# A gated attention and mixture-of-experts layer: part of a matrix series moved from VectorE to TensorE, plain first-layer products, and a new order

## The diff under test

The scaled sum of powers in each group of the polynomial is no longer made by `series_term` on VectorE. ScalarE makes scaled identities (`diag`), TensorE multiplies them with the powers and adds the join product into the same PSUM sum, and `exp_join` on VectorE adds the identity. The joined result of a middle group goes to a buffer of its own instead of `tm[:, i]`. For the first tile, experts 0 to 3 use one plain float32 product per half from `w1f` and `xn`; so `w1h` and `w1l` are made for experts 4 to 7 first and 0 to 3 later. Warm-up products are added, among them `warm_on`, and the order of instructions on all four engines is new (its full lists are cut here).

```diff
-W1_PARTS = E
+PLAIN = 4
...
-        poly = sb("poly", [P, GROUPS, NROT, P])
+        poly = sb("poly", [P, 2, NROT, P])
+        diag = sb("diag", [P, GROUPS, GROUP - 1, P])
...
+            def series_scales(i):
+                act.wait_ge(s_first, 16)
+                unit = COEFF[GROUP * min(i + 1, GROUPS - 1)]
+                for k in range(1, GROUP):
+                    ins = a.activation(diag[:, i, k - 1, :], ident[:, :], ACT.Copy, scale=COEFF[GROUP * i + k] / unit)
+                ins.then_inc(s_diag, 1)
...
             def weights_high(i):
-                part = slice(i * E // W1_PARTS, (i + 1) * E // W1_PARTS)
+                part = (i + PLAIN) % E
...
             def weights_low(i):
-                part = slice(i * E // W1_PARTS, (i + 1) * E // W1_PARTS)
+                part = (i + PLAIN) % E
...
-            def series_term(i, k):
...
-                v.scalar_tensor_tensor(out=poly[:, i], in0=power, scalar=COEFF[GROUP * i + k] / COEFF[GROUP * i],
-                                       in1=start if k == 1 else poly[:, i], op0=ALU.mult, op1=ALU.add
-                                       ).then_inc(s_poly[i], 1)
             def exp_join(i):      
-                dve.wait_ge(s_exp_ps, NROT * (SERIES - 1 - i))
-                dve.wait_ge(s_poly[i], GROUP - 1)
-                v.scalar_tensor_tensor(out=tm[:, i], in0=product, scalar=scale, in1=poly[:, i], ...)
+                last = i == GROUPS - 1
+                dve.wait_ge(s_first, 16)
+                if last:
+                    dve.wait_ge(s_series_ps, 1)
+                else:
+                    dve.wait_ge(s_exp_ps, NROT * (SERIES - 1 - i))
+                v.scalar_tensor_tensor(out=tm[:, 0] if i == 0 else poly[:, i - 1], in0=product,
+                                       scalar=1.0 if last else COEFF[GROUP * (i + 1)] / COEFF[GROUP * i],
+                                       in1=ident[:, :].unsqueeze(1).broadcast_to([P, NROT, P]),
+                                       op0=ALU.mult, op1=ALU.add).then_inc(s_poly if last else s_exp_t, 1)
...
+            def series(i):
+                pe.wait_ge(s_gens, 16)
+                pe.wait_ge(s_exp_t, 2 + (i == 0))
+                pe.wait_ge(s_diag, GROUPS - i)
+                pe.wait_ge(s_d, 1)
+                pe.wait_ge(s_sc, 2 * TILES)
+                after(pe, s_poly, 1 if i < GROUPS - 1 else 0)
+                for k, power in enumerate((ga, tm[:, 0], tm[:, 1])):
+                    ins = m.matmul(pa[:, 2, 0:NROT * P], diag[:, i, k, :], power.rearrange("p r n -> p (r n)"),
+                                   start=(k == 0), stop=(i == GROUPS - 1 and k == GROUP - 2))
+                if i == GROUPS - 1:
+                    ins.then_inc(s_series_ps, 1)
             def exp_join(i, r):
...
-                m.matmul(pa[:, 2, P * r:P * r + P], um[:, 0, r, :], poly[:, 2, r, :] if i == 1 else tm[:, 1, r, :],
-                         start=True, stop=True).then_inc(s_exp_ps, 1)
+                m.matmul(pa[:, 2, P * r:P * r + P], um[:, 0, r, :], poly[:, i, r, :],
+                         start=False, stop=(r == NROT - 1)).then_inc(s_exp_ps, 1)
...
+            def warm_on(products):
+                pe.wait_ge(s_sc, 2 * TILES)
+                for _ in range(products):
+                    m.matmul(pa[:, 1, 0:P], warm[:, :], warm[:, :], start=True, stop=True)
...
             def hidden(t, e, f):
+                par, plain = t % 2, t == 0 and e < PLAIN
...
+                if plain:
+                    m.matmul(bank, w1f[:, e, cols], xn[:, par, :], start=True, stop=True).then_inc(s_h_ps, 1)
+                    return
                 m.matmul(bank, w1l[:, e, cols], xnh[:, par, :], start=True, stop=False)
                 m.matmul(bank, w1h[:, e, cols], xnl[:, par, :], start=False, stop=False)
                 m.matmul(bank, w1h[:, e, cols], xnh[:, par, :], start=False, stop=True).then_inc(s_h_ps, 1)
...
+            warm_on(2)
+            series(2)
+            warm_on(1)
             least_normalizer(1)
-            causal(1)
+            warm_on(2)
+            causal(2)
+            exponents(1)
             norm_t(0)
-            each(exp_join, 1)
-            exponents(1)
-            causal(2)
-            logits(0)
             exponents(2)
             causal(3)
+            warm_on(1)
+            values(1)
+            logits(0)
+            hidden(0, 0, 0)
             exponents(3)
-            values(1)
-            hidden(0, 0, 0)
             hidden(0, 0, 1)
-            each(exp_join, 0)
+            series(1)
+            each(exp_join, 1)
             hidden(0, 1, 0)
             hidden(0, 1, 1)
+            series(0)
+            each(exp_join, 0)
             output(0, 0)
```

More of the change, by code:

```diff
@@ L280, in build @@
         s_exp_u = sem("s_exp_u")
-        s_poly = [sem(f"s_poly{i}") for i in range(GROUPS)]
+        s_poly = sem("s_poly")
+        s_diag = sem("s_diag")
+        s_series_ps = sem("s_series_ps")
         s_rot_ps = sem("s_rot_ps")
@@ L544, in _ @@
             base_sum(0)
+            head_rstd(1)
             expert_shares(0)
             expert_weights(0)
-            head_rstd(1)
             normed_heads(1)
+            empty_rows()
             residual(1)
             norm_rstd(1)
+            norm_low(1)
             base_scale(1)
             gate_abel(0)
-            norm_low(1)
+            expert_shares(1)
             base_sum(1)
-            expert_shares(1)
             expert_weights(1)
+            abel_sum(0)
             head_rstd(2)
@@ L564, in _ @@
             abel_sum(1)
+            gate_abel(1)
             norm_low(2)
@@ L755, in _ @@
             query_log()
-            causal_mask()
             query_rstd_later()
             gate_rows_of(0)
+            series_scales(2)
+            exp_transposed(0)
             exp_power(0)
-            exp_transposed(0)
+            decay(0)
             least_normalizer(0)
-            decay(0)
             transposed(1)
+            series_scales(1)
             transposed(2)
+            series_scales(0)
             exp_power(1)
@@ L771, in _ @@
             scores_out(1, 1)
+            transposed(3)
             head_squares(0)
+            scores_out(2, 0)
+            scores_out(2, 1)
             head_log(0)
             head_rstd(0)
-            scores_out(2, 0)
-            scores_out(2, 1)
+            scores_out(3, 0)
+            scores_out(3, 1)
+            weights_high(2)
             gate_size(1)
@@ L779, in _ @@
             softplus(1)
-            scores_out(3, 0)
-            scores_out(3, 1)
-            weights_high(2)
+            weights_high(3)
             norm_log(0)
+            weights_high(4)
+            gate_rows_of(1)
+            least_normalizer(1)
             norm_rstd(0)
-            gate_rows_of(1)
-            weights_high(3)
+            gate_rows_of(2)
+            weights_high(5)
+            gate_rows_of(3)
+            decay(1)
             norm_t(0)
[L788 to L791, removed]
             decay(2)
-            weights_high(4)
+            weights_high(6)
             decay(3)
@@ L796, in _ @@
             gelu(0, 0, 1)
-            route(0)
-            weights_high(5)
-            weights_high(6)
             gelu(0, 1, 0)
-            gelu(0, 1, 1)
             head_squares(1)
             weights_high(7)
+            gelu(0, 1, 1)
+            route(0)
             gelu(0, 2, 0)
             gelu(0, 2, 1)
+            square_transposed(0)
+            weights_t(0)
             gelu(0, 3, 0)
             gelu(0, 3, 1)
+            gelu(0, 4, 0)
+            square_transposed(1)
+            gelu(0, 4, 1)
+            norm_t(1)
             gelu_abel(0)
[L809 to L813, removed]
+            square_transposed(2)
             gelu(0, 5, 0)
             gelu(0, 5, 1)
-            norm_t(1)
             gelu(0, 6, 0)
-            square_transposed(2)
             gelu(0, 6, 1)
@@ L836, in _ @@
             gelu(1, 4, 0)
+            sums_t(0)
+            gelu_abel(1)
             gelu(1, 4, 1)
             gelu(1, 5, 0)
+            weights_t(1)
             norm_t(2)
-            weights_t(1)
             gelu(1, 5, 1)
@@ L1294, in _ @@
             query_stats(0)
+            folded()
+            head_picks(1)
+            pair_picks(0)
             query_moments(0)
-            folded()
-            pair_picks(1)
+            tile_picks(0)
+            head_picks(0)
+            chunk_picks(0)
             query_variance(0)
-            pair_picks(0)
-            head_picks(1)
+            query_norm(0)
             gate_weights()
-            head_picks(0)
-            query_norm(0)
-            tile_picks(0)
+            query_stats(1)
+            gate_bias(0)
+            query_moments(1)
             query_stats(3)
-            gate_bias(0)
             query_stats(2)
+            query_moments(3)
             query_moments(2)
[L1309 to L1312, removed]
             log_gates(0)
@@ L1347, in _ @@
```

(170 more changed lines are left out.)

107 lines of the change are left out of this document (26 added, 81 removed).

## What the kernel has to compute

```python
x = x + mlstm(layernorm(x), ctx, ctx)          # 4 heads, chunks of 64 tokens, gates, decay matrix
xn = layernorm(x) * ln_gamma + ln_beta
abel_out = gelu(xn @ abel_w + abel_b)
w_dense = softmax of the top 2 of (xn @ moe_gate_w + moe_gate_b), spread over 8 experts
h = gelu(einsum('bsd,edh->ebsh', xn, ew1) + eb1)
moe_out = einsum over e of (h @ ew2 + eb2) * w_dense
for i in range(3):
    moe_out = moe_out @ expm(gens[i])           # gens[i] is 128 x 128, antisymmetric
gate = sigmoid(concat(abel_out, moe_out) @ gc_w + gc_b)
x = x + abel_out * (1 - gate) + moe_out * gate
```

## Where the time went without the edit

| what | before |
|---|---|
| median of 3 runs | 109.36 us (109.17 to 109.83) |
| profiled execution, own time | 109.24 us |
| its span, slowest core | 107.5 us |
| spans of the 8 cores | 105.8 to 107.5 us |
| TensorE busy | 100.0 us, 93% of the span |
| VectorE, ScalarE, GpSimd busy | 75.4, 57.0, 36.6 us |

### One profiled run, no edit

How to read it: one execution, slowest core, us unless ns; L and a number is a source line. 1 busy time by engine, 2 the same in 40 slices (tenths; PEclk the granted TensorE clock), 3 DMA queues, 4 the chain that set the end, 5 groups by cost and what they waited for, 6 DMA issues and landing times. The chain is left out here.

```text
span 107.5 us, 2716 instructions; the slowest of 8 cores (105.8 to 107.5 us)
## 1 busy us (share of the span) xinstructions
PE 100.0 (93%) x897; PEld 92.3 (86%) x897; DVE 75.4 (70%) x315; ACT 57.0 (53%) x157; POOL 36.6 (34%) x81
## 2 busy tenths in 40 slices
PE   6988999993999999999999999999999999999960
PEld 6988878981846998989999989899999999999940
DVE  0546879988939968789696965599585766525852
ACT  4014677358539962564565626466638566536340
POOL 2241200402700367355026856505859303220000
PEclk9999599855579999999999999999999999999997
DMA  2989999600000000000000000000100000100011
GB/s 64 213 202 213 280 296 352 256 18 0 0 3 0 0 6 0 0 0 3 6 0 0 3 0 6 0 0 0 49 6 3 3 0 23 32 0 0 2 47 49
DMA packets 2477, 5.73 MB, mean 53 GB/s; under 512 B 352, under 2 KB 1440, under 8 KB 2208
## 3 DMA queue, kind: packets, MB, share of 16 engines
q1 hardware_dynamic: 2464, 5.57, 18.5%
HBM read 5.05 MB, written 0.52 MB: 52 GB/s over the span
## 5 line engine op out<-in xcount | busy, mean ns | idle before, releaser
L723 ACT ACTIVATE hT<-pb,prm 128x256 f32<-128x256 f32 x64 | 27.5, 469 | 17.8 <-PE pb L1741 17.7
L1755 PE MATMUL pb<-w2s,hT 128*128 128x128 f32 x252 | 33.2, 275 | 0.0
L1755 PEld LDWEIGHTS pb<-w2s,hT 128*128 128x128 f32 x252 | 30.7, 191 | 0.2 <-issue 0.2
L1240 DVE SCALAR_TENSOR_TENSOR acc<-pb,wr,acc 128x128 f32<-128x128 f32 x55 | 16.7, 343 | 8.0 <-PE pb L1755 7.9
L1739 PE MATMUL pb<-xnh,w1l 128*128 128x256 f32 x64 | 21.4, 334 | 0.1
L1741 PE MATMUL pb<-xnh,w1h 128*128 128x256 f32 x64 | 17.9, 280 | 0.0
L1740 PE MATMUL pb<-xnl,w1h 128*128 128x256 f32 x64 | 17.9, 280 | 0.0
L1739 PEld LDWEIGHTS pb<-xnh,w1l 128*128 128x128 f32 x64 | 12.1, 190 | 0.7 <-issue 0.3
L1740 PEld LDWEIGHTS pb<-xnl,w1h 128*128 128x128 f32 x64 | 12.2, 190 | 0.0
L1741 PEld LDWEIGHTS pb<-xnh,w1h 128*128 128x128 f32 x64 | 12.0, 188 | 0.0
L1676 PE MATMUL pb<-warm 128*128 128x128 f32 x30 | 6.6, 409 | 1.0 <-DVE warm L1291 1.0
(11 more groups left out here) (221 smaller groups left out, 212.5 us busy)
## 6 DMA issues: line engine op xcount, KB each, us to landing
w1f<-in_w SPq DMA_DIRECT2D x1, 1024.0 KB, 10.9
w2s<-in_w SPq DMA_DIRECT2D x1, 1024.0 KB, 14.2
vbd<-in_ctx_v SPq DMA_DIRECT2D x1, 792.0 KB, 11.5
xs<-in_x SPq DMA_DIRECT2D x1, 384.0 KB, 4.2
gmat<-in_gens SPq DMA_DIRECT2D x1, 384.0 KB, 5.1
cT<-in_ctx_t SPq DMA_DIRECT2D x1, 384.0 KB, 8.1
out<-res SPq DMA_DIRECT2D x3, 128.0 KB, 1.8
prm<-in_params SPq DMA_DIRECT2D x1, 287.0 KB, 11.4
```

The lines of the kernel that those rows point to most:

```text
L723: a.activation(hT[:, e % 2, f, :], pb[:, f, 0:T], ACT.Gelu, bias=b1[:, HF * e + f:HF * e + f + 1]).then_inc(s_h, 1)
L1240: ins = v.scalar_tensor_tensor(out=acc[:, par, c, :], in0=product, scalar=weight, in1=acc[:, par, c, :], op0=ALU.mult, op1=ALU.add)
L1755: ins = m.matmul(output_bank(t, e, c), hT[:, e % 2, f, P * c:P * c + P], w2s[:, HF * e + f, :], start=(f == 0), stop=(f == HF - 1))
```

## Forecast, written ahead of the run

The prediction took TensorE to bound the kernel from 34 us on, but not before. About 5 us added there, less about 4.5 us given back, made 109.9 us, with a range of 107.6 to 111.8 us.

## Timing with the edit

The kernel now needs 4.9% more time.

The kernel after took 114.92 us in the median of 4 runs (113.83 to 115.22), against 109.41 us (109.17 to 109.83) for the kernel before: ratio 1.0493, 95% interval 1.0401 to 1.0585. It is 5.5 us slower by the medians, beyond the forecast's 107.6 to 111.8 us.

What follows compares the result with a forecast made beforehand.

Steps and rivals of the forecast that it cites:

- TensorE's queue is full behind the first hidden product: From 34 us on TensorE is busy for nearly all the time at full clock, so added work is paid in full.
- Two groups of three float32 products of 384 columns: Behind the first hidden products, where TensorE's queue is full: 1.9 us a group, 3.8 us added for both.
- The eight plain products: On TensorE, each replaces three passes of 0.35 us in all by one product of 0.43 us: 0.6 us added.
- about 5 us added: Sum of added TensorE time: 3.8 us for two groups, 0.6 for plain products, about 0.5 for warm-ups.
- 0.5 us for warm-ups: Extra warm-up products on TensorE, where nothing is idle, cost about 0.5 us.
- What comes back: About 4.5 us given back: two thirds of the loss from 20 to 34 us, and 1 us of small gaps.
- half-clock and idle loss between 20 and 34 us: Before the first hidden product, half-clock work and idle time hold about 5 to 6 us; two thirds come back.
- 1 us of small gaps: Gaps behind the 20 to 34 us stretch, counted as 1 us of the about 4.5 us given back.
- VectorE was relieved: Nine VectorE operations of nearly 0.6 us go away, five of them before 21 us, where VectorE is nearly full.
- The forecast's most favourable case: Clock stays full and lighter VectorE moves the first hidden product forward by more than 7 us: kernel takes 107.8 us.
- The first group: First three 384-column products, about 1.9 us, lie in TensorE's idle stretch before 34 us and add nothing to the sum.
- waiting for the low halves: The first hidden product no longer waits for the low halves of weights and activations, and can start earlier.

## Review

### Why the prediction was wrong

**What bounds the kernel.** The prediction said that TensorE's queue is full behind the first hidden product (the first product of the expert stage) and that what is added there is paid in full. For the kernel after that held: from the first hidden product to the end each core took 73.3 or 73.4 us before and 78.5 to 78.8 us after, and TensorE had no idle time there. It does not hold backwards: work taken out of this kernel's queue is not given back, as told under the main cause below.

**The cost of the added work.** Two groups of three float32 products of 384 columns were put at 1.9 us each; they took 1.94 and 2.01 us. The eight plain products were put at 0.6 us. Alone, in the old order, they made the kernel 0.6 us slower (109.78 against 109.21 us, interval 0.2 to 0.9 us), but lengthened the time behind the first hidden product by only 0.3 us. A triple of the old products takes 0.35 us when it follows another triple, and 0.42 us behind other work (36.63 - 36.28 and 36.28 - 35.86 on the slowest core before), against 0.43 us for the plain one; the forecast priced all eight by the first figure. The Trainium skill, "FP8 and Floating Point Precision", section "TensorE Precision Notes", says that true FP32 takes four passes through the array. The trace comes near it: a plain float32 product of 256 columns holds the queue for 0.43 us, one of the three float32r products for 0.12 us, a factor of 3.6.

Work left out of the sum: the last tile's exponents (0.86 us) and the first join (0.67 us) were moved behind the first hidden product. With them 3.95 + 0.3 + 0.86 + 0.67 = 5.8 us entered that stretch. From this go 0.2 us of idle time that was there before, and 0.3 us by which the last join became shorter (0.93 us before, 0.67 after), which leaves the 5.3 us measured. The forecast's "about 5 us added" comes near this by luck: it counted 0.5 us for warm-ups and 0.6 for plain products, and not the 1.5 us of moved work.

**What comes back: the step that failed.** The prediction took about 4.5 us back, two thirds of the half-clock and idle loss between 20 and 34 us and 1 us of small gaps. It put that loss at 5 to 6 us; the windows of the slowest core before give 6.1 us from 20 to 31 us alone (1.9 us idle, and 4.2 us because 9.1 busy us ran at a clock of 0.55 and 0.52). The stage ahead of the first hidden product gave back 0.3 us (33.4 to 33.1 us, median of the cores). The clock did recover, from 0.929 to 0.961 before to 0.968 to 0.994 after (mean of a whole core), and VectorE was relieved, from 5.36 to 2.51 us busy between 20 and 26 us. But even the two cores whose clock stayed at full speed from 18 to 36 us began their first hidden product at 31.9 us, only 1.5 us ahead of the median core before, and ended at 110.4 us, 3.7 us behind it. So in this kernel a full clock did not bring the 4.5 us either. Two things stood against them: the batch's gate transposes came 1.8 us later (23.4 against 21.6 us), and behind them the first group of scaled sums (2.26 us) stood ahead of the normaliser products, which came 3.1 us later. With the fourteen added warm-ups removed again the time was the same (ratio 1.0489 against 1.0493) at a clock of 0.946 to 0.985, so on balance the warm-ups neither made the loss nor repaid it. The forecast's most favourable case has a slip as well: 5 us added and more than 7 us won would give at most 107.4 us, and not 107.8.

**The first group was booked as free.** It was placed in idle time of TensorE. That time was a wait inside the chain that leads to the first hidden product: TensorE waited for VectorE's `mld` and then ran the normaliser products at once. VectorE and TensorE in the kernel before, and the same two rows in the kernel after (slowest core of each):

```profile
25.80 0.23 DVE L992 TENSOR_TENSOR mld<-cum,mx 128x64 f32<-128x64 f32 x1
26.08 0.41 PE L1558 MATMUL pb<-fst,mld 128*64 128x24 f32 x4 [1.74 <-DVE mld L992]
```

```profile
28.32 0.23 DVE L1006 TENSOR_TENSOR mld<-cum,mx 128x64 f32<-128x64 f32 x1
29.54 0.30 PE L1555 MATMUL pb<-fst,mld 128*64 128x24 f32 x4
```

After, the operand was ready at 28.55 us and the products began 1.0 us later, behind the group and one warm-up product. With only the sums moved to TensorE, in the old order, this group ran for 4.1 us at half clock, and on one core the products waited for 3.3 us behind it; the normaliser came 4.5 us later (29.5 against 25.0 us), of which 1.1 us stood already at the gate transposes, and the kernel took 114.96 us against 109.21.

**The first hidden product was not waiting for the low halves.** The prediction counted on its no longer waiting for them. In the kernel before TensorE had no idle time in front of it, and plain products alone, in the old order, moved it by 0.1 us. In the kernel after its result waited: the first GELU came 2.0 us later than before (36.5 against 34.5 us). The fourth tile's exponents now stand behind that product, so ScalarE makes the fourth tile's decay, then a table load of 1.28 us (as before), and only then the GELU. The Trainium skill, "ScalarE activation tables: per-element evaluation and per-set limits", section "What a function is on this engine", puts one such load between functions of different sets at 1283 ns; the trace agrees. In the kernel after this lateness cost nothing that shows, as TensorE had other work to do: with these exponents put back ahead of the first hidden product the first GELU came at 33.6 us, and the ratio was 1.0467 (1.0356 to 1.0579) against 1.0493.

**The main cause of the outcome.** The kernel after is slower because TensorE, which has no idle time behind the first hidden product, got 5.8 us more work there, most of it the polynomial's sums (3.95 us), and because that product came only 0.3 us earlier. Which part of the change is to blame has no single answer, as the effects do not add up. Medians of the eight cores, in us:

| kernel | first hidden product | from there to the end | ratio |
|---|---|---|---|
| before | 33.4 | 73.3 | |
| after | 33.1 | 78.6 | 1.0493 |
| before, with only the sums moved to TensorE | 37.5 | 74.9 | 1.0523 |
| after, with the sums back on VectorE | 33.3 | 78.1 | 1.0434 |
| the same, with the fourth tile's exponents ahead of the first hidden product | 33.2 | 77.5 | 1.0491 |
| after, with the middle and last groups of sums left out | 31.8 | 77.5 | none |

Moving the sums alone costs 5.7 us, as much as the whole change. But 4.1 us of that lie ahead of the first hidden product, where two of the three groups stand in the old order; in the kernel after the loss lies behind it. The new order with plain products and warm-ups, and with the sums back on VectorE, still takes 113.82 us: removing the sums gave back only 1.1 us. There TensorE is busy for 11.30 us of the 14 from 36 to 50 us instead of 14.00 (one core), and waits for the first GELU (1.4 us), for the polynomial's join (1.0 us) and once more for 0.4 us. These 2.7 us and the 1.8 us of moved work and plain products are most of the 4.8 us by which this stretch is longer than before. In the kernel after no such wait is left, and the stretch is only 0.5 us longer again: the sums take the time of the waits. With two groups left out the stage ahead of the first hidden product is the same code as after; that product came earlier there in an execution in which five of the eight cores kept the full clock. Of the 3.95 us taken away 1.1 us came off, and TensorE stood idle for 2.1 us.

So the added sums and the new order are each enough for a loss of over 4 us. What the new order alone costs, without plain products and warm-ups, was not run, and which placement in it costs most stays open. With the fourth tile's exponents moved back ahead of the first hidden product the GELU wait went away and a 1.7 us wait at the join took its place; with the gates put back in one block the kernel became slower (1.0575 with the sums on TensorE, 1.0556 without). Why the gate transposes come 1.8 us later in the new order stays open too.

### What to carry to other kernels

Idle time of the bound engine inside a dependency chain is not room for new work: work placed ahead of the chain's next product delays it, and here it ran at half clock for twice its price (4.1 instead of 1.9 us). When work is moved onto the bound engine, count every product that changes sides of the milestone, and look at both sides of it: the time up to the first hidden product and the time from there to the end. Undo the part in the new kernel and also do it alone in the old one: here the two answers were 1.1 and 5.7 us, and either one alone would have misled. Two losses of the same size can lie in different places, as the two sides of the milestone show.

### What the hardware showed

A higher granted clock did not mean less time: with 0.968 to 0.994 against 0.929 to 0.961 the kernel was 4.9% slower. Cores of one execution of the kernel after differed in their half-speed stretch: the clock between 24 and 28 us was 0.55 to 1.00, and the first hidden product began at 31.9 us on the cores at full speed and at 34.5 us on those at 0.55 and 0.57. And the same products in another order changed the clock: with the second batch's gates put together it was 0.50 to 0.61 between 24 and 28 us on the eight cores, although TensorE was busy for 3.65 us or more of these 4 us. The first hidden product came 1.7 us later in that order, by the clock and by the order itself; the two were not separated.
